# Three of eight late expert units moved into the second shared product, and expert numbers replaced by home numbers

## What was changed

Units 8, 9 and 10 of the experts go into slots 14, 15 and 13 during the second shared product: ScalarE splits one ahead of each of the pairs 1, 2 and 3 of its row tiles, VectorE after them. The five other late units go into slots 8 to 12 in the routed stage. The output buffer `acc` of the second shared product moves out of slot 13 into a region that the input product of the experts has left. So that two units of one expert lie side by side, the units lie in memory in another order, and a small chain on VectorE turns each tile's expert number into a home (which pair of slots) and a count of splits to wait for; TensorE takes both from one loaded number. The loops of ScalarE and VectorE over pairs of row tiles, and their first three steps of the routed stage, are written out.

```diff
--- before.py
+++ after.py
@@ -46,10 +46,12 @@
 
 U_WK, U_WV, U_WQ, U_W1, U_W2, U_EIN, U_SIN, U_SOUT, U_EXP = 0, 1, 2, 3, 4, 5, 9, 13, 15
 N_UNITS = U_EXP + 2 * EXPERTS
-LATE = 8
+LATE = 5
+MID_SLOTS = (14, 15, 13)
+HOMES = 8
 U_LATE = N_UNITS - LATE
 SLOT_WK, SLOT_WV, SLOT_WQ, SLOT_W1, SLOT_W2 = 4, 5, 6, 14, 15
-SLOT_EIN, SLOT_SIN, SLOT_SOUT, SLOT_LATE = 0, 4, 11, 16 - LATE
+SLOT_EIN, SLOT_SIN, SLOT_SOUT, SLOT_LATE = 0, 4, 11, 8
 
 
 S_X = 2.0 ** 8
@@ -192,11 +194,11 @@
         r = slots(13)
         sil_s = r.put("sil_s", [128, 2, 417], F32)
         h32_s = r.put("h32_s", [128, 2, 417], F32)
-        acc = slots(13).put("acc", [P, 2, D], F32)
         hsh = slots(8, 3).put("hsh", [128, HB, N_NODES], F16)
         hsl = again(r_g).put("hsl", [128, HB, N_NODES], F16)
         r = again(r_f)
         got = r.put("got", [128, 2, 2 * HID], F16)
+        acc = region(r.at, 2 * D * 4).put("acc", [P, 2, D], F32)
         y = r.put("y", [128, 2, D], F32)
         pad0 = r.put("pad0", [128, D], F32)
         heT = [r.put("heT0", [128, 2, HB, 128], F16), again(r_g).put("heT1", [128, 2, HB, 128], F16)]
@@ -749,8 +751,7 @@
             act.dma_start(out[N_NODES + 128:N_NODES + 256, :], pad0[:, :]).then_inc(pad_out, 16)
 
 
-            for u in range(7, 2 * EXPERTS - LATE):
-                split_hi(U_EXP + u, u)
+            split_hi(U_EXP + 7, 7)
 
             def sout(i):
                 for b in range(2):
@@ -768,12 +769,15 @@
 
             sout(0)
             turned_hi(0, 0)
-            with act.Fori(1, T // 2) as i:
+            act.wait_ge(slots_ok, 1)
+            act.wait_ge(si_lo, 24)
+            for i in range(1, T // 2):
+                if i <= 3:
+                    split_hi(U_EXP + 7 + i, MID_SLOTS[i - 1])
                 sout(i)
 
 
             act.wait_ge(acc_out, 16 * T)
-            act.wait_ge(slots_ok, 1)
 
             def weighted(i, b):
 
@@ -783,17 +787,17 @@
                     act.wait_ge(added[b], 16 * i)
                 act.activation(y[:, b, :], ps[:, b, :], ACT.Copy, scale=wsl[:, bass.ds(j, 1)]).then_inc(y_ok, 1)
 
-            def routed(i, units):
+            def routed(i, units=0):
                 for b in range(2):
                     turned_hi(i, 1) if b == 0 else turned_hi(i + 1, 0)
-                    if units:
-                        split_hi(2 * i + (U_LATE + b), 2 * i + (SLOT_LATE + b), (U_LATE + b) % 2)
+                    if b < units:
+                        split_hi(2 * i + (U_LATE + b), 2 * i + (SLOT_LATE + b))
                     weighted(i, b)
-            routed(0, True)
-            with act.Fori(1, LATE // 2) as i:
-                routed(i, True)
-            with act.Fori(LATE // 2, MAX_TILES // 2) as i:
-                routed(i, False)
+            routed(0, 2)
+            routed(1, 2)
+            routed(2, 1)
+            with act.Fori(3, MAX_TILES // 2) as i:
+                routed(i)
             weighted(MAX_TILES // 2, 0)
 
 
@@ -1226,7 +1230,22 @@
                     hits, rt[0:1, 8, 2:3, 1:EXPERTS].broadcast_to((1, JW, EXPERTS - 1)),
                     iop[0:1, 0:JW].rearrange("p (j e) -> p j e", e=1).broadcast_to((1, JW, EXPERTS - 1)), ALU.is_le))
                 link(dve.tensor_reduce(eids[:, 0:JW], hits, AX.X, ALU.add))
-                dve.tensor_copy(eidt[:, :], eids[:, 0:JW]).then_inc(eid_ok, 1)
+
+            def expert_homes():
+
+                eids = rt[0:1, 10:12, :, :].rearrange("p a t e -> p (a t e)")
+                e, home, need = (eids[:, JW * k:JW * (k + 1)] for k in range(3))
+                fifth, last = thr[0:1, 0:JW], padw[0:1, 0:JW]
+                link(dve.tensor_scalar(home, e, 4.0, 3.0, ALU.is_equal, ALU.mult))
+                link(dve.tensor_scalar(fifth, e, 4.0, None, ALU.is_gt))
+                link(dve.tensor_tensor(home, home, e, ALU.add))
+                link(dve.tensor_tensor(home, home, fifth, ALU.subtract))
+                link(dve.tensor_scalar(need, e, 2.0, 2.0, ALU.mult, ALU.add))
+                link(dve.tensor_tensor(need, need, fifth, ALU.add))
+                link(dve.tensor_scalar(last, e, 7.0, None, ALU.is_equal))
+                link(dve.tensor_tensor(need, need, last, ALU.subtract))
+                link(dve.scalar_tensor_tensor(out=home, in0=need, scalar=float(HOMES), in1=home, op0=ALU.mult, op1=ALU.add))
+                dve.tensor_copy(eidt[:, :], home).then_inc(eid_ok, 1)
 
             def place_slots():
 
@@ -1335,11 +1354,12 @@
             slot_tables()
             sin_steps(18, 19)
             low_unit(5)
-            sin_steps(19, 21)
+            sin_steps(19, 20)
+            expert_homes()
+            sin_steps(20, 21)
             low_unit(6)
             sin_steps(21, 24)
-            for u in range(7, 2 * EXPERTS - LATE):
-                split_lo(U_EXP + u, u)
+            split_lo(U_EXP + 7, 7)
 
             dve.wait_ge(si_lo, 24)
 
@@ -1362,19 +1382,21 @@
 
             sout(0)
             turned_lo(0, 0)
-            with dve.Fori(1, T // 2) as i:
+            for i in range(1, T // 2):
                 sout(i)
-
-            def routed(i, units):
+                if i <= 3:
+                    split_lo(U_EXP + 7 + i, MID_SLOTS[i - 1])
+
+            def routed(i, units=0):
                 for b in range(2):
                     turned_lo(i, 1) if b == 0 else turned_lo(i + 1, 0)
-                    if units:
-                        split_lo(2 * i + (U_LATE + b), 2 * i + (SLOT_LATE + b), (U_LATE + b) % 2)
-            routed(0, True)
-            with dve.Fori(1, LATE // 2) as i:
-                routed(i, True)
-            with dve.Fori(LATE // 2, MAX_TILES // 2) as i:
-                routed(i, False)
+                    if b < units:
+                        split_lo(2 * i + (U_LATE + b), 2 * i + (SLOT_LATE + b))
+            routed(0, 2)
+            routed(1, 2)
+            routed(2, 1)
+            with dve.Fori(3, MAX_TILES // 2) as i:
+                routed(i)
 
 
         @block.tensor
@@ -1735,14 +1757,15 @@
 
             def expert(i, b):
                 j = 2 * i + b
-                e = pe.value_load(eidt[0:1, bass.ds(j, 1)], min_val=0, max_val=EXPERTS - 1)
+                homed = pe.value_load(eidt[0:1, bass.ds(j, 1)], min_val=2 * HOMES, max_val=2 * EXPERTS * HOMES + EXPERTS - 1)
+                home = homed % HOMES
                 pe.wait_ge(ht_hi, j + 1)
                 pe.wait_ge(ht_lo, j + 1)
                 if later(i, b, 2):
                     pe.wait_ge(y_ok, j - 1)
-                pe.wait_ge(w_lo, e * 2 + U_EXP + 2)
+                pe.wait_ge(w_lo, (homed >> 3) + U_EXP)
                 product(ps[:, b, :], lambda h, k: heT[b][:, h, k, :],
-                        lambda h, k: weight(e * 2 + k // 4, h, k % 4), HB).then_inc(ex_ps, 1)
+                        lambda h, k: weight(home * 2 + k // 4, h, k % 4), HB).then_inc(ex_ps, 1)
 
             pe.wait_ge(eid_ok, 1)
 
@@ -1794,7 +1817,8 @@
     weights = [units(kv[:, :D]), units(kv[:, D:]), units(a["L0_mix_Wq"].T), units(a["L0_gnn_W1"]),
                units(a["L0_gnn_W2"]), units(a["L0_ffn_expert_in_w"].T), paired(a["L0_ffn_shared_in_w"].T),
                units(a["L0_ffn_shared_out_w"].T)]
-    weights += [units(a["L0_ffn_expert_out_weight"][e].T) for e in in_turn]
+    halves = _np.concatenate([units(a["L0_ffn_expert_out_weight"][e].T) for e in in_turn])
+    weights += [halves[:10], halves[15:], halves[10:15]]
     gate = _np.concatenate([a["L0_ffn_group_gate_w"], a["L0_ffn_expert_gate_w"]])
     arrays = {
         "x": a["x"],
```

## What the kernel has to compute

```python
h_shared = _swiglu(flat @ shared_in_w.T)
out_shared = h_shared @ shared_out_w.T + shared_out_b          # second shared product
...
disp = g_idx[:, None] * EG + topi                              # two experts of one group of four
h_expert = _swiglu(flat @ expert_in_w.T)                       # one input product for all experts
...
for e in range(E):
    routed = routed + comb[:, e:e + 1] * (h_expert @ expert_out_weight[e].T)
return (out_shared + routed).reshape(Bx, Tx, Cx)
```

## The kernel as it stood

| what | value |
|---|---|
| median of 3 runs | 709.08 us |
| profiled execution, its own time | 707.57 us |
| span of its trace | 705.8 us |
| PE busy over the span | 683.6 us (97%) |
| VectorE busy | 312.3 us (44%) |
| ScalarE busy | 295.3 us (42%) |
| GpSimd busy | 198.7 us (28%) |
| second shared product in the trace | about 470 to 531 us |
| routed stage in the trace | about 531 us to the end |

### One profiled run, no edit

How to read it: one execution, slowest core, us unless ns; L and a number is a source line. 1 busy time by engine, 2 the same in 40 slices (tenths; PEclk the granted TensorE clock), 3 DMA queues, 4 the chain that set the end, 5 groups by cost and what they waited for, 6 DMA issues and landing times.

```text
span 705.8 us, 12231 instructions
## 1 busy us (share of the span) xinstructions
PE 683.6 (97%) x3971; PEld 412.7 (58%) x3972; DVE 312.3 (44%) x695; ACT 295.3 (42%) x431; POOL 198.7 (28%) x217
## 2 busy tenths in 40 slices
PE   9989999999999999999999999999998989999995
PEld 4656777675555666666655555555554444555552
DVE  5888777558465543433306775321114332111110
ACT  5665654423276564545615433420005443222220
POOL 3300000049300111111212342340005655445442
PEclk9999999999999999999999999999999999999998
DMA  8510000004443132001110322234115986566653
GB/s 250 151 61 1 1 1 1 1 15 136 164 126 113 60 117 91 29 29 40 48 59 1 120 100 79 88 113 142 57 44 173 275 221 137 122 132 132 134 104 45
DMA packets 17742, 65.57 MB, mean 93 GB/s; under 512 B 2345, under 2 KB 2685, under 8 KB 13737
## 3 DMA queue, kind: packets, MB, share of 16 engines
q1 hardware_dynamic: 6911, 35.38, 15.5%
q0 software_dynamic: 7776, 21.24, 14.0%
q10 hardware_dynamic: 3018, 8.46, 3.7%
HBM read 49.79 MB, written 15.28 MB: 92 GB/s over the span
## 4 chain that ended last, share of the span: by engine, by line
PE 79%; DMA 8%; ACT 3%; DVE 3%; issue 3%; POOL 1%; POOLq 0%; ACTq 0%; DVEq 0%; SPq 0%
PE ps L1392 61%; PE ps L1566 6%; DMA stage<-weights 6%; PE ps L1495 4%; PE ps L1710 2%; PE ps L1549 1%; DMA out<-acc 1%; PE ps L1427 1%; PE ps L1614 1%; ACT wslots L503 1%; DMA got<-hid,gcur 1%; DVE wslots L814 1%; PE ps L1726 1%; PE ps L1605 1%; DMA x_sb<-x 0%
## 5 line engine op out<-in xcount | busy, mean ns | idle before, releaser
L1392 PE MATMUL ps<-wslots,heT 128*128 x648 | 144.2, 379 | 1.6 <-issue 0.9
L1392 PE MATMUL ps<-wslots,fT 128*125 128x512 f16 x480 | 107.1, 380 | 0.3 <-DVE fT L1122 0.2
L1392 PEld LDWEIGHTS ps<-wslots,heT 128*128 128x128 f16 x648 | 62.9, 98 | 72.2 <-issue 2.6
L1392 PE MATMUL ps<-fT,wslots 128*128 128x417 f16 (+1 forms) x576 | 102.4, 340 | 0.0
L814 DVE SCALAR_TENSOR_TENSOR wslots<-stage,wslots 128x2048 f16<-128x2048 f32 (+1 forms) x30 | 70.3, 2345 | 43.7 <-ACT wslots L503 43.7
L1392 PEld LDWEIGHTS ps<-wslots,fT 128*125 128x125 f16 (+1 forms) x480 | 64.4, 136 | 35.6 <-DVE fT L1122 0.5
L1392 PEld LDWEIGHTS ps<-fT,wslots 128*128 128x128 f16 x576 | 55.9, 97 | 45.4
L424 POOL TENSOR_TENSOR he<-h,he 125x512 f16<-125x512 f32 x20 | 23.1, 1155 | 158.3 <-ACT he L691 158.3
L503 ACT ACTIVATE wslots<-stage 128x2048 f16<-128x2048 f32 (+1 forms) x30 | 57.0, 1905 | 22.9 <-DMA stage<-weights 20.4
L469 POOL DMA_INDIRECT out<-y,scur x27 | 48.0, 1778 | 62.2 <-ACT y L784 41.6
L1360 DVE COPY heT<-ps 128x1024 f16<-128x1024 f16 x27 | 18.6, 689 | 95.4 <-PE ps L1710 95.4
(11 more groups left out here) (240 smaller groups left out, 870.2 us busy)
## 6 DMA issues: line engine op xcount, KB each, us to landing
stage<-weights SPq DMA_DIRECT2D x31, 1024.0 KB, 5.0
hid<-he ACTq DMA_DIRECT2D x10, 500.0 KB
out<-acc ACTq DMA_DIRECT2D x10, 250.0 KB
x_sb<-x SPq DMA_DIRECT2D x1, 1120.0 KB
x_sb<-x SPq DMA_DIRECT2D x1, 672.0 KB
out<-pad ACTq DMA_DIRECT2D x2, 256.0 KB, 2.2
x_sb<-x SPq DMA_DIRECT2D x1, 448.0 KB
got<-hid,gcur POOLq DMA_INDIRECT x27, 5.0
```

What stands on the lines that cost most here:

```text
L1392: ins = pe.matmul(out_ap, left(lh, k), right(rh, k), start=start and k + lh + rh == 0, stop=stop and k == blocks - 1 and lh == 1)
```

## Expected

TensorE was taken to bound the stages where the change acts; 709.08 us less 3.0 us of its idle time in the routed stage, with the added work off the path, gave 706.0 us, 8 times in 10 between 703.0 and 709.3.

## Timing with the edit

New time over old: 0.9961, so close to no change.

The changed kernel took 703.91 us (median of 20 runs, 701.89 to 707.83), the kernel before 706.54 us in 20 runs beside them (701.89 to 709.88). The ratio is 0.9961, 95% interval 0.9945 to 0.9978: 0.39% faster, about 2.8 us.

A forecast was written before the change was run, and what follows sets the result against it.

The forecast's parts named there:

- Size: Routed stage: 3.9 us of TensorE idle up to 560 us stays; of 3.3 us between 560 and 600 us, 0.3 is kept.
- What is added: Three splits in the second shared product and ten tiny VectorE operations, about 2 us, lie off the path.
- The strongest way to the other side: Second shared product: splits delay the output buffer, TensorE waits at three pairs, about 2 us each; near 712 us (slower: 0.07).
- the base: Starting time of the kernel before, 709.08 us, from which the forecast took off 3.0 us.
- the reason is an indirect one: Routed stage: ScalarE waits 19.3 us for loads, weighing queues behind, GpSimd waits 14.6 us for y, next fetch goes out late.
- the prediction's second reason: Routed stage: loads crowd the fetches; worst stretch, 543 to 549 us, idles 2.69 us at a DMA share of 0.95.
- the sum: Whole kernel: 709.08 - 3.0, about 706.0 us, from TensorE idle time removed between 560 and 600 us.

## Afterwards

### Why the prediction was right, and what it had wrong

The change moved three 1 MB loads of expert weights and their splits out of the routed stage (27 tiles: fetch by GpSimd, multiply on TensorE, put back by GpSimd) into the second shared product. The measured gain is 0.39% (ratio 0.9961, 0.9945 to 0.9978), and its cause is that move: with the three splits put back and every other part of the change left in, the ratio was 1.0011; with only the three last loads left out of the kernel before it was 0.9938.

- Size. Said: idle time of TensorE up to 29 us into the routed stage, 3.9 us, stays, and of the 3.3 us behind it 3.0 go. Measured in the traces: 3.96 to 3.94 us in the first 30 us, 3.20 to 0.27 us in the next 40. The stage and what follows became 2.76 us shorter, and the ratio is worth 2.8 us (1.6 to 3.9 by its interval). So close a match is in part luck: with the three splits put back, one execution idled 0.00 us in those 40 us and not 3.20.
- What is added costs nothing. Said: three splits in the shared product and ten tiny VectorE operations lie off the path. TensorE was busy for 59.00 of 59 us of the second shared product, with a DMA share of 0.42 instead of 0.27. The ten operations took 2.7 us from the first start to the last end (about 2 us were forecast), and TensorE waited for nothing there.
- The strongest way to the other side, the output buffer held up by splits and loads, was there in part: VectorE waited 33.8 us for the buffer's stores instead of 25.1 us. TensorE has two banks for that product and did not wait once.
- The level. The forecast of 706.0 us stood on the median of three runs, 709.08 us; twenty runs put it at 706.54 us. The term that was off is the base, not the difference.
- The mechanism was half of it. Said: ScalarE waits for a load, so the weighing of the tile, the put and the next fetch come late, and the loads crowd the fetches. Taking away only the waiting for the last three loads gave 0.9976 (0.9956 to 0.9996), and 2.2 of 3.2 us of idle stayed. With one split for every second tile ScalarE never waited, and the ratio was 0.9981 (0.9960 to 1.0002) with 2.7 us of idle. So the step "the reason is an indirect one", by ScalarE's order, was a part of the story and not the whole. One gap in the kernel before's own trace follows that path, but the two runs without waits gained 0.24% and 0.19%, and leaving the three loads out gained 0.62%.
- What the prediction did not see is the third part of a late unit: VectorE's low split, 2.29 us with two operands in SBUF, stops GpSimd where the two meet. In the two kernels just named a fetch's descriptors then took 2.76 to 3.04 us instead of 1.00, and those fetches landed after 8.8, 8.9 and 10.2 us against 4.7 us (median) once the loads are over; 1.8 to 2.0 us of that is the writing itself, and the rest is not explained by it. In the trace of the kernel before it stretched the puts (2.6 instead of 1.6 us) and one copy (2.4 instead of 0.8 us), so the next fetch went out late. With that operation replaced by one that reads nothing, and all loads and waits kept, the kernel before came to 0.9943 (0.9917 to 0.9968). The write of zeros that stood in for it is also 1.4 us shorter, so a load could start sooner; in the kernel with one split for every second tile, where nobody waits for a load, the same edit took the ratio from 0.9981 to 0.9943 (0.9921 to 0.9965).
- The crowding of the fetches by the loads, the prediction's second reason, was there. Three fetches whose descriptors were written in 1.00 us landed after 8.5 us in the kernel before and in the one without the waiting, and one after 8.7 us in the kernel with one split for two tiles and zeros; the first of the two longer gaps in the later part of the kernel before, 1.67 of the 3.20 us, stands behind such a fetch.

The three parts don't add up to a sum. The likely reason is slack: once the loads are over, TensorE takes a fetch 7.6 to 7.9 us after it went out and the fetch lands after 4.7 us, so a delay of up to about 3 us, by this estimate, costs nothing, and only what comes together does. In single traces, low splits without the last loads left 0.31 us of idle in the later part, loads without low splits that read 0.77 us, both without the waiting 2.2 us, and all three 3.2 us. Why the sum came out: it counted TensorE's idle time where three units would no longer be, and such a count holds whichever of their three parts makes the idle time. It would have misled whoever tried to get the same gain by reordering ScalarE.

What stays open: the shares of waiting, traffic and the stop of GpSimd, since the intervals (about 0.2% either way) are as wide as the differences between them, and since the write of zeros takes 0.91 us instead of 2.29 us. Of the first 30 us of the stage, 1.6 of 3.9 us went when the last three loads of the changed kernel were left out too. The other 2.3 us were not isolated by a run of their own. The traces point at the low split: the second fetch of the stage went out 9.4 us after the first turned copy in the kernel before and in five of the six others that have a low split for each of the first two tiles (9.7 us in the sixth), 7.8 us after it with one split for every second tile, and 7.0 us with zeros; and the kernel before with its late low splits writing zeros idled 0.72 us there, though in its fastest execution.

### What to carry to other kernels

Work taken out of a stage is priced by the critical engine's idle time in the stretch that it leaves, between stretches aligned at the same point of the work; here this held although the mechanism was half misread. To find the mechanism, take the parts of the moved work away one by one (the transfer, the wait for it, the operation on each engine): here a smaller operation, on an engine that no wait of TensorE names, gave as much when it was taken away from eight units (0.9943, with the stage freed 1.4 us sooner as well) as three transfers did (0.9938). Before a stage that lives on indirect fetches, look at each transfer instruction's own duration on GpSimd; one that is sometimes 1.00 us and sometimes 2.8 us is being stopped, and the other engine that runs at that moment is the suspect.

### What the runs showed of the hardware

- The low split, a VectorE operation with two operands in SBUF, stopped GpSimd's copies and its descriptor writing until it ended. In the changed kernel (timeline, VectorE, then GpSimd) the 128x1 copies that take 0.2 to 0.8 us elsewhere end with the low split:

```profile
542.28 2.29 DVE L818 SCALAR_TENSOR_TENSOR wslots<-stage,wslots 128x2048 f16<-128x2048 f32 x1 [3.69 <-ACT wslots L505]
548.94 2.29 DVE L818 SCALAR_TENSOR_TENSOR wslots<-stage,wslots 128x2048 f16<-128x2048 f32 x1 [2.55 <-ACT wslots L505]
```

```profile
541.95 2.64 POOL L454 COPY gcur<-gidx 128x1 uint32 x1
...
548.51 2.75 POOL L454 COPY gcur<-gidx 128x1 uint32 x1
```

The copies end at 544.59 and 551.26 us, the splits at 544.57 and 551.23 us. Four fetches whose descriptor writing began while a low split ran (2.26, 2.76, 2.77 and 3.04 us long) ended 0.9 us after it. The Trainium skill, SBUF — State Buffer, "Who interferes with whom", says that a VectorE instruction with two SBUF inputs contends with a GpSimd instruction that reads SBUF, and that one with at most one SBUF input, outside the two-port modes, does not. The trace agrees: in the kernel whose late low splits write zeros the fetches' descriptors took 995 ns on average, also where the two ran at the same time. The same section infers that `tensor_tensor`, an operation with two SBUF inputs, does not stall descriptor writing; beside this SCALAR_TENSOR_TENSOR the indirect fetches' descriptor writing was stalled, 2.77 us against 1.00 us.

- The load of 1 MB into the stage lands in 4.8 us (median) in the second shared product and in 6.9 us in the routed stage of the kernel before, beside fetches and puts that themselves keep the DMA engines 0.61 busy.
- The granted clock of TensorE differed between executions after the same gap: a wait of 2.41 us left it at 1.00 in the kernel before, a wait of 2.40 us was followed by 0.50 in the kernel without its last three loads, and the 16 matmuls that turn a tile and the 24 of its product then took 7.9 us instead of 6.4 us.
- Single executions of the kernel before differ by 8 us (701.89 to 709.88 us in 20 runs), and with the same eight late loads and splits the idle time of the later part was 3.2 us in the profiled execution of the kernel before and 0.00 us in that of the kernel with the splits put back, the fastest of its 12. A trace shows what can happen there; only medians show what does.
